# Score matmuls over 128 rows, context projections tied to top-k fills, cross attentions ranked without a gap, values loaded in two parts

**Profile.** How to read it: one execution, slowest core, us unless ns; L and a number is a source line. 1 busy time by engine, 2 the same in 40 slices (tenths; PEclk the granted TensorE clock), 3 DMA queues, 4 the chain that set the end, 5 groups by cost and what they waited for, 6 DMA issues and landing times.

```text
span 1173.6 us, 17699 instructions; the slowest of 8 cores (1158.6 to 1173.6 us)
## 1 busy us (share of the span) xinstructions
PE 945.9 (81%) x6414; PEld 508.3 (43%) x6414; DVE 758.3 (65%) x1234; ACT 660.0 (56%) x1252; POOL 118.6 (10%) x341
## 2 busy tenths in 40 slices
PE   5653988458656877778878897998999999999997
PEld 4432776346433232323433333444554554555453
DVE  0442512123688899999779988656666876786880
ACT  0332221244324675764445767776595786787686
POOL 0110000433334000000000000000100000000000
PEclk9966979656665797976667868789797998999898
DMA  3598810653532011102020211033043224124000
GB/s 99 141 160 175 180 39 1 155 124 89 110 98 75 9 37 38 23 16 69 0 79 2 58 37 32 7 70 92 20 100 69 59 47 98 40 56 89 23 2 6
DMA packets 75096, 77.10 MB, mean 66 GB/s; under 512 B 10139, under 2 KB 66651, under 8 KB 72883
## 3 DMA queue, kind: packets, MB, share of 16 engines
q1 hardware_dynamic: 75010, 75.97, 28.5%
HBM read 51.97 MB, written 23.78 MB: 65 GB/s over the span
## 4 chain that ended last, share of the span: by engine, by line
PE 43%; DVE 17%; DMA 7%; ACT 6%; issue 5%; SPq 3%; POOL 2%; DVEq 0%; ACTq 0%; POOLq 0%
PE net_psum L1041 12%; PE net_psum L1085 12%; PE net_psum L1060 11%; DVE net_rest L1301 6%; DVE net_top_a L1297 5%; DVE net_top_b L1317 4%; ACT net_probs L1209 4%; DMA k_cross<-net_side_parts 3%; PE net_psum L1068 2%; DMA qs_cross<-net_shift_rows_x 1%; DVE net_partial L1311 1%; PE net_psum L1167 1%; PE net_psum L1158 1%; PE net_psum L1114 1%; PE net_psum L1144 1%
## 5 line engine op out<-in xcount | busy, mean ns | idle before, releaser
L1209 ACT ACTIVATE net_probs<-net_psum,net_exp_bias_plain 128x512 f32<-128x512 f32 (+1 forms) x464 | 282.9, 687 | 64.9 <-PE net_psum L1060 63.2
L1311 DVE TENSOR_REDUCE net_partial<-net_psum 128x1 f32<-128x512 f32 (+1 forms) x416 | 253.6, 663 | 72.2 <-PE net_psum L1041 71.3
L1041 PE MATMUL net_psum<-ks_cross,qs_cross 75*128 75x512 bf16 (+1 forms) x768 | 220.6, 377 | 28.3 <-DVE net_rest L1301 23.5
L1060 PE MATMUL net_psum<-qs_cross,ks_cross 75*128 75x256 bf16 (+1 forms) x1248 | 224.9, 293 | 22.3 <-ACT net_probs L1209 13.6
L1085 PE MATMUL net_psum<-net_probs,net_values_x 128*32 128x256 f32 (+1 forms) x2496 | 187.1, 418 | 15.2 <-ACT net_probs L1209 12.6
L1060 PEld LDWEIGHTS net_psum<-qs_cross,ks_cross 75*128 75x128 bf16 (+1 forms) x1248 | 114.1, 104 | 133.1 <-ACT net_probs L1209 64.8
L1209 ACT ACTIVATE net_probs<-net_psum,net_exp_bias_topk 128x512 f32<-128x512 f32 (+1 forms) x208 | 133.6, 685 | 58.5 <-PE net_psum L1068 57.6
L1196 ACT ACTIVATE net_below<-net_psum 128x512 bf16<-128x512 f32 (+1 forms) x208 | 115.8, 596 | 40.0 <-PE net_psum L1060 40.0
L1297 DVE MAX8 net_top_a<-net_psum 128x8 f32<-128x1601 f32 x64 | 116.7, 1824 | 28.0 <-PE net_psum L1041 27.9
L1041 PEld LDWEIGHTS net_psum<-ks_cross,qs_cross 75*128 75x128 bf16 x768 | 68.7, 105 | 118.2 <-issue 35.4
L1317 DVE MAX8 net_top_b<-net_rest 128x8 f32<-128x1601 f32 x64 | 116.9, 1826 | 1.7
(11 more groups left out here) (255 smaller groups left out, 976.5 us busy)
## 6 DMA issues: line engine op xcount, KB each, us to landing
ks_cross<-k_cross SPq DMA_DIRECT2D x72, 300.2 KB
net_values_x<-v_cross SPq DMA_DIRECT2D x6, 864.0 KB
k_cross<-net_side_parts SPq DMA_DIRECT2D x24, 192.0 KB
qs_cross<-q_parts SPq DMA_DIRECT2D x24, 150.0 KB, 7.7
v_cross<-net_side_rows SPq DMA_DIRECT2D x24, 144.0 KB
q_parts<-w_mod_sb SPq DMA_DIRECT2D x15, 192.0 KB, 2.2
q_parts<-w_first_sb SPq DMA_DIRECT2D x15, 192.0 KB, 3.6
qs_self<-q_parts SPq DMA_DIRECT2D x16, 150.0 KB, 3.2
```

Source lines behind the costliest of these rows:

```text
L1041: last = pe.matmul(out[:, at:at + c1 - c0], qs[l][g][0:rows_q, h, qt * 128:qt * 128 + 128], ks[l][g][0:rows_q, h, c0:c1], start=True, stop ...
L1060: last = pe.matmul(bank("st", l, n, u)[0:p, i * width:(i + 1) * width], ks[l][g][0:rows_q, h, c * 128:c * 128 + p], qs[l][g][0:rows_q, h, ...
L1209: act.activation(probs[0:p, slot["probs", l, n, c][0], q0:q0 + BANK], bank("st", l, n, u)[0:p, :], ACT.Exp, bias=exp_bias["topk" if kind = ...
L1311: dve.tensor_reduce(out, psum[:, first_bank, 0:k * width].rearrange("p (k n) -> p k n", k=k), AX.X, ALU.max, negate=True).then_inc(s_free[ ...
```

**Timings so far.**

| what | value |
|---|---|
| measured, median | 1178.83 us |
| profiled execution, time of the slowest core's device run | 1175.46 us |
| its span on the slowest core | 1173.6 us |
| spans of the 8 cores | 1158.6 to 1173.6 us |
| granted TensorE clock, mean of a core | 0.804 to 0.829 |
| TensorE busy | 945.9 us, 81% |
| VectorE busy | 758.3 us, 65% |
| ScalarE busy | 660.0 us, 56% |
| GpSimd busy | 118.6 us, 10% |
| VectorE idle ahead of its first modulation result | 20.8 us |
| granted clock, 200 to 300, 300 to 400, 400 to 500 us | 0.61, 0.64, 0.88 |
| granted clock, 500 to 600, 600 to 700, 700 to 800 us | 0.70, 0.76, 0.85 |

**Task.**

```python
x = L0(x, cond, ctx)       # layernorm, attention to ctx as evidence, router over 3 experts, gate
x = L1(x, cond, ctx)       # windowed self-attention (64), top-k cross attention, SwiGLU
x = L2(x, cond, ctx)       # self-attention, cross attention to ctx, GELU MLP
x = L3(x, ctx, cond)       # cross attention to the modulated, normalised ctx

# top-k cross attention of L1
scores = jnp.einsum('bqhd,bkhd->bhqk', q, k) / jnp.sqrt(D)
top_s, top_i = jax.lax.top_k(scores, 16)
attn = jax.nn.softmax(top_s, axis=-1)            # other keys get nothing

# cross attention of L2 and L3
o = softmax(scores) @ v ; x = x + o @ w + b
```

**Patch.** Score matmuls read all 128 rows of their operands; rows 64 and up of the operand tiles are cleared first, by VectorE in the modulation phase (cross) and by GpSimd in the experts phase (self), and the queries of plain self-attention are loaded with 80 rows, the last ones zero. Instance `a` of lane "x" is ranked from 4a and no longer from 10a. A projection may begin only once fill number j + 4 of the top-k steps has been planned, and is ranked 8. The values of a cross attention come in two loads, the first 6 chunks of 128 keys and the rest, with a semaphore each. Several planned lengths are lowered.

```diff
...
-def modulation(nc, tag, cond_sb, silu_t, w, bias, gate_bias, ones_row, columns, plus_one, of_silu, gates, weights_ready):
+def modulation(nc, tag, cond_sb, silu_t, w, bias, gate_bias, ones_row, columns, plus_one, of_silu, gates, weights_ready, zero_spare):
...
             @block.vector
             def _(dve):
+                zero_spare(dve)
                 dve.wait_ge(out_ready, 1)
...
-        base = -1000 + 10 * (0 if layer == 0 else 3) + b + 5 if l == "s" else 10 * a
+        base = -1000 + 10 * (0 if layer == 0 else 3) + b + 5 if l == "s" else QUADS * a
...
-        add("SP", ("vload", l, a), 0.12, keys + ([last] if a > 0 else []), base - 4)
+        if l == "x":
+            passed = [(("pv", l, 4 * a - 1, V_FIRST // 2 - 1), 0.2)] if a > 0 else []
+            add("SP", ("vload", l, a), 0.06, keys + passed, base - 4)
+            add("SP", ("vrest", l, a), 0.12, keys + ([last] if a > 0 else []), base - 4)
+        else:
+            add("SP", ("vload", l, a), 0.06, keys + ([last] if a > 0 else []), base - 4)
...
-                    add("PE", ("fill", l, n, i), 0.23 if kind == "cross" else 0.5, after, rank,
+                    add("PE", ("fill", l, n, i), 0.22 if kind == "cross" else 0.5, after, rank,
...
-                    add("DVE", ("red", l, n, i), 0.67 if whole or kind != "cross" else 0.4, [(("fill", l, n, i), 0.15)] + free, rank,
+                    add("DVE", ("red", l, n, i), 0.56 if whole or kind != "cross" else 0.35, [(("fill", l, n, i), 0.15)] + free, rank,
...
-                add("PE", ("st", l, n, u), 0.24 if l == "x" else 0.4, after, rank, ("unit" if l == "x" else one, ("st", l, n, u)))
+                add("PE", ("st", l, n, u), 0.22 if l == "x" else 0.4, after, rank, ("unit" if l == "x" else one, ("st", l, n, u)))
...
-                    add("ACT", ("below", l, n, u), 0.63, ready_at + ([(("below", l, *earlier), 0)] if earlier else []), rank)
-                    add("PE", ("mask", l, n, u), 0.24,
+                    add("ACT", ("below", l, n, u), 0.54, ready_at + ([(("below", l, *earlier), 0)] if earlier else []), rank)
+                    add("PE", ("mask", l, n, u), 0.22,
...
-                add("ACT", ("exp", l, n, u), 0.66, ready_at, rank, ("probs", ("probs", l, n, c)) if first else None, [("st", l, n, u)])
+                add("ACT", ("exp", l, n, u), 0.56, ready_at, rank, ("probs", ("probs", l, n, c)) if first else None, [("st", l, n, u)])
...
-                    after = after + [(("vload", l, a), 6.0 if l == "x" else 2.2)]
+                    after = after + [(("vload", l, a), 4.0 if l == "x" else 2.2)]
...
-                add("PE", ("pv", l, n, k), 1.15 if len(pair) == 2 else 0.65, after, base + g - 2 if l == "x" else base, takes,
+                add("PE", ("pv", l, n, k), 1.0 if len(pair) == 2 else 0.6, after, base + g - 2 if l == "x" else base, takes,
...
-        rank, part = 500 + j, n / T
-        add("SP", ("sidein", j), 0.06, [(("side", j - SIDE), 0.2)] if j >= SIDE else [], rank)
+        rank = B * QUADS
+        begun = ("fill", "x", *divmod(j + 4, HQ * QT))
+        add("SP", ("sidein", j), 0.06, [(begun, 0)] + ([(("side", j - SIDE), 0.2)] if j >= SIDE else []), rank)
...
-    ROWS_QUERY = {"topk": ROW_MASK, "cross": ROW_MASK, "self": ROW_MASK, "window": ROW_END}
+    rows_kept = {"topk": ROW_MASK, "cross": ROW_MASK, "self": ROW_FULL, "window": ROW_MASK}
...
-                    sp.dma_start(qs[l][g][0:ROW_MASK, :, :], q_parts[b, :, HQ * g:HQ * g + HQ, :]
+                    sp.dma_start(qs[l][g][0:rows_kept[kind], :, :], q_parts[b, 0:rows_kept[kind], HQ * g:HQ * g + HQ, :]
...
-                        last = pe.matmul(out[:, at:at + c1 - c0], qs[l][g][0:rows_q, h, qt * 128:qt * 128 + 128],
-                                         ks[l][g][0:rows_q, h, c0:c1], start=True, stop=True)
+                        last = pe.matmul(out[:, at:at + c1 - c0], qs[l][g][0:ROWS_ALL, h, qt * 128:qt * 128 + 128],
+                                         ks[l][g][0:ROWS_ALL, h, c0:c1], start=True, stop=True)
...
+                    if l == "x" and k == V_FIRST // 2 - 1:
+                        pe.wait_ge(v_rest_loaded, 32 * (a + 1))
...
+        def zero_rows(eng, tiles, done):
+            for tile in tiles:
+                eng.memset(tile[ROW_SPARE:ROWS_ALL, :, :], 0.0).then_inc(done, 1)
...
+                   lambda dve: zero_rows(dve, ks_cross + qs_cross, spare_zero_cross))
...
+                    lambda pool: zero_rows(pool, ks_self + qs_self, spare_zero_self))
...
```

More of the change, by code:

```diff
@@ L30 @@
 ROW_END = ROW_MASK + NWIN
+ROWS_ALL, ROW_SPARE, ROW_FULL = 128, 64, 80
 EXP_BIAS = -40.0
@@ L438 @@
 P_RING = 6
+V_FIRST = 6
 VW = H * (D + 1)
@@ L605, in attend @@
                     after = after + [(("pv", l, n, k - 1), 0)]
+                if l == "x" and k == V_FIRST // 2 - 1:
+                    after = after + [(("vrest", l, a), 4.0)]
                 takes = None
@@ L819, in net @@
         x_added = per_lane("x_added")
-        v_loaded = per_lane("v_loaded")
+        v_loaded, v_rest_loaded = per_lane("v_loaded"), sem("v_rest_loaded")
         stats_part, stats_ready, spread_ready, root_ready, rows_ready, x_turned, xt_ready = (
@@ L877, in vload, with vrest @@
                     b, layer, _ = lanes[l].instances[a]
+                    if l == "x":
+                        if a > 0:
+                            sp.wait_ge(pv_done[l], nth("pv", l, 4 * a - 1, V_FIRST // 2 - 1))
+                        after_context(layer, b)
+                        sp.dma_start(v_tile(l)[:, 0:V_FIRST, :], v_cross[layer][b, 0:V_FIRST * 128, :]
+                                     .rearrange("(c p) n -> p c n", p=128)).then_inc(v_loaded[l], 16)
+                    else:
+                        if a > 0:
+                            sp.wait_ge(pv_done[l], nth("pv", l, 4 * a - 1, len(lanes[l].pairs()) - 1))
+                        sp.wait_ge(stored[b], stores_until(b, STAGES.index(("qkv1", "qkv2")[layer])))
+                        sp.dma_start(v_tile(l)[:, :, :], v_self[b].rearrange("(c p) n -> p c n", p=128)).then_inc(v_loaded[l], 16)
+                def vrest(l, a):
+                    b, layer, _ = lanes[l].instances[a]
                     if a > 0:
                         sp.wait_ge(pv_done[l], nth("pv", l, 4 * a - 1, len(lanes[l].pairs()) - 1))
[L880 to L888, removed]
+                    after_context(layer, b)
+                    full = LC // 128
+                    sp.dma_start(v_tile(l)[:, V_FIRST:full, :], v_cross[layer][b, V_FIRST * 128:full * 128, :]
+                                 .rearrange("(c p) n -> p c n", p=128)).then_inc(v_rest_loaded, 16)
+                    sp.dma_start(v_tile(l)[0:SIZE[-1], full, :], v_cross[layer][b, full * 128:LC, :]).then_inc(v_rest_loaded, 16)
                 def kload(l, n):
@@ L901, in qload @@
                 def qload(l, n):
-                    a, b, g, _ = lanes[l].steps[n]
+                    a, b, g, kind = lanes[l].steps[n]
                     layer = lanes[l].instances[a][1]
@@ L948, in _ @@
                 sp.wait_ge(set_once, 2)
-                does = {"vload": vload, "kload": kload, "qload": qload, "shiftD": shift_send, "store": keep_rows,
+                does = {"vload": vload, "vrest": vrest, "kload": kload, "qload": qload, "shiftD": shift_send, "store": keep_rows,
                         "sidein": side_bring, "sidekeep": side_keep, "out": out}
@@ L1037, in fill @@
                     out = psum[:, slot["fill", l, n, i][0]:slot["fill", l, n, i][-1] + 1, :].rearrange("p k n -> p (k n)")
-                    rows_q = ROWS_QUERY[kind]
                     for t, c0, c1, at in lanes[l].fills(n)[i]:
                         h, qt = divmod(t, QT)
-                        last = pe.matmul(out[:, at:at + c1 - c0], qs[l][g][0:rows_q, h, qt * 128:qt * 128 + 128],
-                                         ks[l][g][0:rows_q, h, c0:c1], start=True, stop=True)
+                        last = pe.matmul(out[:, at:at + c1 - c0], qs[l][g][0:ROWS_ALL, h, qt * 128:qt * 128 + 128],
+                                         ks[l][g][0:ROWS_ALL, h, c0:c1], start=True, stop=True)
                     last.then_inc(s_ready[l], 1)
@@ L1056, in scores @@
                     take(pe, "st", l, n, u)
-                    p, rows_q = lanes[l].size[c], ROWS_QUERY[kind]
+                    p = lanes[l].size[c]
                     q0, width = (c * 128, 128) if kind == "window" else (0, T)
@@ L1060, in scores @@
                         last = pe.matmul(bank("st", l, n, u)[0:p, i * width:(i + 1) * width],
-                                         ks[l][g][0:rows_q, h, c * 128:c * 128 + p], qs[l][g][0:rows_q, h, q0:q0 + width],
+                                         ks[l][g][0:ROWS_ALL, h, c * 128:c * 128 + p], qs[l][g][0:ROWS_ALL, h, q0:q0 + width],
                                          start=(i == 0), stop=kind != "topk", skip_group_check=True)
@@ L1074, in weigh @@
                     if k == 0:
```

(27 more changed lines are left out.)

**After the run.** Faster: a run takes 3.7% less time than it did.

The changed kernel took 1131.98 us (median of 11 runs, 1124.72 to 1135.83); the kernel before, run beside it, took 1174.14 us (median of 10). The ratio is 0.9631, 95% interval 0.9596 to 0.9667: 3.7% faster. Some executions fall into a second, slower state of the chip; median times here are over all executions and ratios over those outside that state, so a ratio can differ a little from the quotient of two times. The profiled execution took 1129.64 us with a span of 1127.6 us on core 5, the core that is shown of before too.

What follows compares the result with a forecast made beforehand. From the first top-k fill on, two stretches in a row set the time: VectorE's top-k passes, then cross attentions bound by TensorE. Sum: 1178.8 - 20 - 5 - 12 - 8 = 1134 us, range 1100 to 1163.

Steps and rivals of the forecast that it cites:

- If more active rows raise the granted clock by 0.02, the stretch gains another 8 us: Cross attentions behind the top-k stretch, bound by TensorE: 128-row matmuls might raise the granted clock by 0.02, gaining 8 us.
- Projections held back: Context projections wait for fill j + 4: top-k passes start about 20 us earlier, 5 us less waiting inside that stretch.
- The strongest way to no gain: Top-k stretch: late projections on TensorE's in-order queue may stretch 28 fills, ending near 1170 us; within 2% had chance 0.18.
- 12 us for ranks without a gap and values in two parts: Cross stretch, 447 us to the end: both close small bubbles at instance borders and a 6.9 us values wait; 12 us.
- 128-row matmuls cost nothing by themselves: Score matmuls on TensorE: over 128 rows they stream the same columns, so no added time.
- The clearing lies inside 20.8 us of VectorE's idle time: VectorE's clearing should fit in its 20.8 us of idle time ahead of the first modulation result.

**Why the prediction was right in its sum and wrong in its parts.**

The main cause of the measured 3.7% is the granted TensorE clock. Reading 128 rows in the score matmuls where 75 were read before, the spare ones zeros, raised its mean from 0.80 to 0.83 up to about 0.88. The rows alone, in the old order, took 1144.97 us beside 1175.25 us (ratio 0.9714, 0.9609 to 0.9818); the new order (all other edits: projections tied to fills, ranks, planned lengths, values in two loads) with 75 rows took 1178.35 us (1.0027); both together 0.9631, all as ratios to the kernel before. By these ratios the rows are worth 34 us (2.9%) in the old order and 46 us (4.0%) in the new one, and without them nothing is gained. In each of the comparisons that change the rows alone, the clock moved with the time.

The forecast, 1134 us with a range of 1100 to 1163, held the measured 1131.98 us: 45 us less than 1178.8 us were forecast, and 42.2 us less than the 1174.14 us of the kernel before, run beside it, were measured. Point by point:

- **"If more active rows raise the granted clock by 0.02, the stretch gains another 8 us"**, said of the cross attentions behind the top-k stretch. This is the step that failed: the direction was right, the size far too small. The mean clock rose by about 0.065, and not in the cross attentions alone. In one order, slowest core against slowest core, and with nothing but the rows changed from 75 to 128 it went from 0.65 to 0.82 between 300 and 400 us, from 0.76 to 0.96 between 600 and 700 us, and from 0.93 to 1.00 between 1000 and 1100 us. 18.4 us of the gain came in the top-k stretch (439.0 to 420.6 us) and 28.4 us behind it (457.9 to 429.5 us). The price of a step of the clock was about right: 8 us for 0.02 make an estimated 28 us for the 0.07 of that last stretch. What was missed is how far the clock rises, and that it helps the top-k stretch too. The forecast gave the clock nothing in the top-k stretch, where VectorE's passes set the pace, but there VectorE also waits for score matmuls: 38.0 us ahead of first passes with 75 rows and 20.0 us with 128, and these 18.0 us are nearly the whole 18.4.
- **Projections held back: 20 us from an earlier start and 5 us from fewer waits.** The start was right: the first top-k pass moved from 296.4 to 277.5 us. Taking the 25 us as a term that can be added by itself was wrong. As the only edit, with 75 rows, it gave a ratio of 0.9990 (0.9952 to 1.0029). With the low clock the new order won 19.3 us at the start and gave back 10.0 us in the top-k stretch, where VectorE waited 38.0 us for score matmuls and no longer 27.9 us, and 9.7 us behind it, where 3.7 us of projection matmuls now lie; what the rest of the 9.7 us is stays open. With 128 rows, undoing the edit alone took 1151.54 us, about 17 us more than the changed kernel (ratio 0.9775 for 0.9631).
- **The strongest way to no gain, that projections hold fills on TensorE's in-order queue and the early start is given back.** With nothing from the clock this was priced near 1170 us, which still counted the 12 us of the next point, and 1178.35 us was measured for the new order with 75 rows (1166.68 beside 1165.06 us for the projections alone, on another chip). That the order gives the start back at a low clock is shown; that it is the queue which holds the fills is argued from the longer waits of VectorE for score matmuls.
- **12 us for ranks without a gap and values in two parts.** For the ranks this was wrong: with the gap between them put back alone, the kernel took 1131.95 us (0.9621, 0.9552 to 0.9689). The 6.9 us wait for values that stood in the chain before is not among the longest pieces of the chain after, but a 7.3 us store of projected keys is. The loads of the values and the planned lengths were not tried alone; together with the ranks they gained nothing that can be measured, as the kernel that had them and 128 rows, but the old projections, gave 0.9775 (0.9689 to 0.9860) where 128 rows alone gave 0.9714 (0.9609 to 0.9818).
- **128-row matmuls cost nothing by themselves.** Right. Shortest, median and longest of the score matmuls with keys on the partitions, and of their weight loads, in ns, of the kernel before:

```profile
L1060 PE MATMUL net_psum<-qs_cross,ks_cross x1248: 269/273/421, 369.1 to 1162.3; 75*128 75x256 bf16 x165, 75*65 75x256 bf16 x14
L1060 PEld LDWEIGHTS net_psum<-qs_cross,ks_cross x1248: 95/98/181, 369.0 to 1162.2; 75*128 75x128 bf16 x165, 75*65 75x65 bf16 x14
```

and of the kernel after:

```profile
L1080 PE MATMUL net_psum<-qs_cross,ks_cross x1248: 269/273/421, 329.1 to 1117.3; 128*128 128x256 bf16 x165, 128*65 128x256 bf16 x14
L1080 PEld LDWEIGHTS net_psum<-qs_cross,ks_cross x1248: 95/98/153, 329.0 to 1117.2; 128*128 128x128 bf16 x165, 128*65 128x65 bf16 x14
```

  The durations are the same, so a mean tells only how many matmuls ran at the lower clock. Between 900 and 1100 us, groups by line and shape (count, busy us, mean ns) before and after:

```profile
L1060 PE MATMUL net_psum<-qs_cross,ks_cross 75*128 75x256 bf16 x405 | 69.3, 285 | 1.8 <-DMA qs_cross<-net_shift_rows_x 1.8
```

```profile
L1080 PE MATMUL net_psum<-qs_cross,ks_cross 128*128 128x256 bf16 x468 | 87.1, 274 | 0.3 <-ACT net_probs L1231 0.2
```

  The Trainium skill, "TensorE: Matmul & The Clock Gate", section "LDWEIGHTS (loading the stationary operand)", says that the time of a weight load goes with its columns and not with its rows; the trace agrees, with a median of 98 ns at 75 and at 128 rows.
- **The clearing lies inside 20.8 us of VectorE's idle time.** Wrong. The first clearing began at 13.85 us, when 12.9 us of idle time were already over, since its block begins only behind the one in front of it; four clearings of 5.4 us each, about 6.7 us apart, and four short ones then put VectorE's first modulation result off by 19.7 us (41.5 for 21.7 us). Only a part of that reached the next phase: its first load of the context was issued 2.1 to 5.5 us later on the eight cores (on the core shown 42.5 for 37.1 us).

So a clock term that was at least 26 us too small (34 us measured for 8) stood beside terms for the order that were too large (37 us summed; no gain with 75 rows, and about 10 us between the rows alone, 0.9714, and the whole change, 0.9631, whose intervals overlap). The sum came out because the two errors had opposite signs, which is luck.

**What to carry to other kernels.**

Where many matmuls use part of the rows and the granted clock is visibly below 1, try padding the contraction with zeros before reworking the order: here the matmuls of one shape did not get longer, and the clock rose. One kernel has shown this, so look at the clock after the change. Do not add the gain of an edit of the order to that of the clock: run both with and without the other, since the projections that were moved into a full stretch gained 17 us at the high clock and nothing at the low one. Idle time ahead of an instruction can be used for new work only from the moment its block begins.

**What the runs showed of the hardware.**

The granted clock depended on how many rows the matmuls read, also where the added rows held only zeros. In one order 75, 96 and 128 rows gave core clocks of 0.810 to 0.832, 0.841 to 0.873 and 0.879 to 0.887, at the same count of matmuls and nearly the same share of busy time (81% of the span with 75 rows, 78% with 128). Between 1000 and 1100 us the kernel before was granted 0.93 on every core, a mix of the two levels of 1.2 and 2.4 GHz in which 2.4 GHz held most of the time; the changed kernel was granted 1.00 on every core, all at 2.4 GHz. Two rows of this stretch show it, the core with the busiest TensorE before and the one with the least busy TensorE after (length, busy us of PE, PEld, DVE, ACT, POOL, clock, DMA share, GB/s). Before, core 3:

```profile
1000.00:1100.00 100.00, 98.61 (x892) 49.09 (x891) 78.21 (x143) 75.39 (x130) 4.57 (x21) 0.93 0.27 61
```

After, core 4:

```profile
1000.00:1100.00 100.00, 96.06 (x979) 52.67 (x990) 67.87 (x126) 84.41 (x148) 3.92 (x20) 1.00 0.15 34
```

In the new order with 75 rows the clock of this stretch was 0.93 to 0.95 on six cores and 1.00 on two.

The Trainium skill, "TensorE: Matmul & The Clock Gate", section "Part 1: The HAM clock gate (the "warmup" mystery)", describes the slow level as the default, from which activity of the array releases it. The runs do not show that default: the first 20 us of the changed kernel were granted 1.00 with TensorE busy 29% of the time. They do show that the share of busy time alone does not decide the level: a stretch that was 98.6% busy was granted 0.93, and one that was 96.1% busy 1.00.

Clearing 64 rows of 6404 bf16 elements on VectorE took 5.39 us each, with 1.28 us between two of them, so that they began 6.7 us apart.
